# ACT's order in the slot where the value product ends: result copy first, exponent second

**Trace summary.** The page is one execution under the profiler, slowest core; times in us unless marked ns, Lnnn a source line. Parts: engine busy times, 40 slices in busy tenths (PEclk is TensorE's granted clock), DMA queues, the critical chain, the costliest instruction groups (busy, mean ns, idle before and its releaser), DMA issues.

```text
span 1603.4 us, 24244 instructions
## 1 busy us (share of the span) xinstructions
PE 1345.0 (84%) x7178; PEld 685.5 (43%) x7178; DVE 1104.5 (69%) x2138; ACT 692.0 (43%) x1695; POOL 729.8 (46%) x967
## 2 busy tenths in 40 slices
PE   4988899889998656677788989879988989889868
PEld 2444344444443324345555445434444444444344
DVE  4444887887888686788987433377777777777645
ACT  3222444454443232556665444354444444444321
POOL 2322776776774330034414322266556566556400
PEclk9989999999999866789989999989999999999979
DMA  6000666656655604100012000067766766766630
GB/s 248 26 30 0 139 116 143 139 114 137 143 112 106 145 10 160 51 1 1 1 47 86 26 27 0 1 125 141 145 128 129 152 130 129 155 130 132 126 69 27
DMA packets 380014, 149.31 MB, mean 93 GB/s; under 512 B 352121, under 2 KB 353785, under 8 KB 379442
## 3 DMA queue, kind: packets, MB, share of 16 engines
q1 hardware_dynamic: 378466, 147.96, 41.6%
q10 hardware_dynamic: 1488, 0.59, 0.1%
HBM read 63.58 MB, written 1.05 MB: 40 GB/s over the span
## 4 chain that ended last, share of the span: by engine, by line
PE 53%; DVE 21%; issue 12%; ACT 7%; POOL 5%; DMA 1%; ACTq 0%; DVEq 0%; POOLq 0%
PE PS L632 11%; PE PS L634 11%; PE PS L633 11%; PE PS L834 6%; PE PS L849 6%; DVE arena L1686 4%; DVE arena L1670 3%; PE PS L649 2%; PE PS L855 2%; POOL arena L1440 2%; POOL arena L1362 2%; PE PS L680 1%; ACT arena L1212 1%; DVE arena L1695 1%; ACT arena L1220 1%
## 5 line engine op out<-in xcount | busy, mean ns | idle before, releaser
L632 PE MATMUL PS<-arena 128*128 128x512 f16 (+6 forms) x1164 | 433.5, 374 | 65.6 <-DVE arena L1826 15.4
L633 PE MATMUL PS<-arena 128*128 128x512 f16 (+6 forms) x1164 | 432.1, 373 | 0.0
L634 PE MATMUL PS<-arena 128*128 128x512 f16 (+6 forms) x1164 | 431.2, 372 | 0.0
L1686 DVE SCALAR_TENSOR_TENSOR arena<-arena 128x512 f16<-128x512 f32 (+1 forms) x256 | 277.3, 1083 | 22.1 <-POOL arena L1440 20.4
L1435 POOL TENSOR_TENSOR arena<-arena 128x1 f32<-128x1 f32 x320 | 136.6, 427 | 289.6 <-DVE arena L1679 288.0
L1212 ACT ACTIVATE arena<-PS,arena 128x768 f32<-128x768 f32 (+1 forms) x192 | 159.2, 829 | 249.2 <-DVE arena L1670 131.5
L834 PE MATMUL PS<-arena 128*128 128x512 f16 x960 | 238.8, 381 | 5.9 <-DMA arena<-arena 5.6
L1362 POOL TENSOR_TENSOR arena<-arena 128x512 f16<-128x512 f32 (+2 forms) x144 | 184.3, 1291 | 77.3 <-ACT arena L1120 41.9
L632 PEld LDWEIGHTS PS<-arena 128*128 128x128 f16 (+3 forms) x1164 | 116.5, 100 | 212.5 <-issue 56.5
L1440 POOL TENSOR_SCALAR arena<-arena 128x512 f16<-128x512 f32 (+1 forms) x256 | 207.2, 809 | 0.1
L1670 DVE TENSOR_REDUCE arena<-PS 128x1 f32<-128x768 f32 (+1 forms) x192 | 165.3, 861 | 60.3 <-PE PS L634 59.7
(11 more groups left out here) (200 smaller groups left out, 1842.6 us busy)
## 6 DMA issues: line engine op xcount, KB each, us to landing
arena<-x_wq SPq DMA_DIRECT2D x16, 1024.0 KB, 6.0
arena<-x_wo SPq DMA_DIRECT2D x16, 1024.0 KB, 6.0
arena<-ctx SPq DMA_DIRECT2D x2, 2048.0 KB, 10.1
arena<-x_wk SPq DMA_DIRECT2D x2, 2048.0 KB, 12.2
arena<-x_wv SPq DMA_DIRECT2D x2, 2048.0 KB, 17.0
arena<-arena SPq DMA_TRANSPOSE x256, 3.7
arena<-f_up SPq DMA_DIRECT2D x1, 4096.0 KB, 14.1
arena<-f_down SPq DMA_DIRECT2D x1, 4096.0 KB, 24.4
```

The source lines that it names most:

```text
L632: pe.matmul(ps, lh, rh, start=first, stop=False)
L633: pe.matmul(ps, lh, rl, start=False, stop=False)
L634: return pe.matmul(ps, ll, rh, start=False, stop=last)
L1686: dve.scalar_tensor_tensor(out=m.split[:, k % 4, 1, :], in0=s.prob[:, prob_ring(a, k), :], scalar=inv[:, k % 4:k % 4 + 1], in1=m.split[:, ...
```

**Timings so far.**

| what | before |
|---|---|
| median of 3 runs (lowest to highest) | 1614.97 us (1606.25 to 1615.01) |
| the profiled execution: its time, its span | 1605.23 us, 1603.4 us |
| PE, DVE, ACT, POOL busy over the span | 1345.0, 1104.5, 692.0, 729.8 us |
| first attention, 200 to 500 us: PE, DVE, ACT busy | 274.34, 246.70, 135.36 us of 300 |
| last attention, 1080 to 1530 us: PE, DVE, ACT busy | 401.74, 325.41, 201.65 us of 450 |
| L1220, the copy: count, median | 64, 587 ns |
| wait for L1220 of DVE L1703; of PE L849 | 52.0 us in 34 times; 41.0 us in 23 times |

**Computes.**

```python
q = (query @ wq)  # 32 heads of 128; L0: rotary embedding on q and k, L3: rms_norm on q and k
k = (key @ wk)    # 8 heads, each shared by 4 query heads
v = (value @ wv)
raw = jnp.einsum('bhqd,bhkd->bhqk', q, k) / scale     # L0: 512 keys, L3: 512 + 256 keys
attn = jax.nn.softmax(raw + mask, axis=-1)
out = jnp.einsum('bhqk,bhkd->bhqd', attn, v)
x = x + jnp.tanh(g) * (out.reshape(bs, sq, -1) @ wo)
```

**Patch.** In ACT's slot the loop with the copy of the result moves ahead of the exponent (or, in a unit slot of the last attention, ahead of the squares). No instruction is added or taken away; the waits of each stay with it.

```diff
                         act.activation(m.Q[0][:, :, k * P:(k + 1) * P], heads(PS[:, BANK_T, :]),
                                        ACT.Identity, scale=qcol[:, 0:1]).then_inc(m.s.un_hi, 1)
+                for j, g, step in a.group_steps(i, n, first, tail):
+                    if step == 3 and m is not None:
+                        act.wait_ge(s.valued, 4 * j + g + 1)
+                        act.activation(m.O[0], heads(PS[:, BANK_O, :]), ACT.Copy).then_inc(s.o_hi, 1)
                 item = None if tail else a.back(i, n, units, tail)
                 if item and item[1] == "tile":
                     k = item[2]
...
                 elif item and a is A3:
                     act.wait_ge(m.s.un_mm, NT * (i + 1) + item[2] + 1)
                     act_squares(act, scores_bank(a, n), item[2] % 2, m.s.un_sq)
-                for j, g, step in a.group_steps(i, n, first, tail):
-                    if step == 3 and m is not None:
-                        act.wait_ge(s.valued, 4 * j + g + 1)
-                        act.activation(m.O[0], heads(PS[:, BANK_O, :]), ACT.Copy).then_inc(s.o_hi, 1)
                 if m is not None:
                     act_convert(act, m, i, n, units and not tail)
```

**After the run.** The edit saved 3.0% of the run time.

The changed kernel takes 1560.27 us (median of 4 runs, 1557.37 to 1561.97), the kernel before 1610.61 us (4 runs, 1604.67 to 1615.01): a ratio of 0.9698 with a 95% interval of 0.9667 to 0.9728, so 3.0% faster. The profiled execution of after took 1561.94 us.

A forecast was written before the change was run, and what follows sets the result against it. TensorE was taken to bound both attentions, busy for nine tenths of either. Of its 62.4 us gap ahead of step 4 about 50 us closes and 42 us is kept: 1615 - 42 = 1573 us, range 1553 to 1599 us.

The forecast's parts named there:

- The 50 us: Ahead of step 4, over 64 groups: about 50 us of TensorE's 62.4 us gap was to close.
- the step that failed: First attention: the 0.59 us copy fits in ACT's 0.91 us idle time; step 4 starts some 1.7 us sooner.
- the step that held: Last attention: the copy ends at 1254.92, before TensorE is through at 1255.75, so the 1.36 us gap closes.
- VectorE's wait: Last attention: the 1.60 us that VectorE waits for the copy shrinks too; no share of the gain was stated.
- What was to come back: Waits elsewhere, by VectorE and register work ahead of step 4, return some of the 50 us; 42 us kept.
- The way to the other side: All 64 slots: exponent behind product and copy, probabilities 0.59 us late, about 1653 us; chance of over 1% slower 0.04.

**Why the prediction was right, and where a step of it was not.**

**The main cause.** Before, ACT's exponent, with its wait for a row maximum, stood between the end of the value product and the copy of its result, and TensorE, the busiest engine, sat idle for that copy, and for register instructions of its own behind it, ahead of step 4, the product with the output weights: 62.4 us in all. With the copy first the gap is 15.9 us. That this wait is the main cause was shown by four kernels with the same instructions, a second copy of the result being put behind the exponent: with step 4 and VectorE both released by the first copy the kernel took 1558.9 us, with step 4 alone made to wait for the second copy 1625.6 us (66.7 us more), with VectorE alone made to wait for it 1582.9 us (24.0 us more). These are the prices of waiting for a copy that comes later than the copy of before did, and not shares of the gain: the first is larger than the whole gain, and goes along with 15.2 us more of matmul time, some of it at the lower clock behind the waits.

**The forecast** was 1573 us, in a range of 1553 to 1599 us; 1560.3 us was measured. Its sum was: 62.4 us of gap, about 50 us of it closed, 42 us kept, taken from 1615 us. The gap closed by 46.5 us. The ratio of 0.9698 on 1610.61 us is a gain of 48.6 us (43.8 to 53.6 us by its interval), and the two profiled spans differ by 43.3 us. So the size kept was a few microseconds too small, and the base was 4.4 us too high: 1615 was the median of three runs, and a fourth brought it to 1610.61 us. The 50 us was not worked out group by group, so that it lies within 4 us of the 46.5 is in part luck.

**First attention: the step that failed.** The prediction had the copy fit into ACT's idle time of 0.91 us before the slot's exponent, and step 4 start some 1.7 us sooner. It read the order of work in the trace of before as if it would stay. Once its gaps closed, TensorE ran further ahead of VectorE's maxima, by 0.70 us in this group. After the change its product ended at 305.09, but ACT was busy with the exponent of the slot *before*, which had itself waited for its maximum and began at 305.28; the copy came at 306.00, and step 4 still waited 0.90 us. Step 4 thus started 1.02 us sooner by this gap, and not 1.7. Over the stage the gap fell from 30.7 to 13.2 us, and the stage became 18.6 us shorter. Of the 13.2 us left, 5.3 stand in six groups like this one, 3.1 in six where the copy ends just as TensorE comes free and its register instructions follow, and 2.9 in one group. With the change in this attention alone the kernel took 1590.3 us beside 1612.6.

**Last attention: the step that held.** The copy was forecast to end before TensorE was through with the work ahead of step 4, and it did: the gap fell from 31.6 to 2.8 us, and the stage became 29.8 us shorter. The row of before that the prediction read put its 1.36 us down to a conversion of weights next in ACT's queue and not to the copy, which the prediction passed over; the copy had ended 0.52 us before step 4 began, and register instructions of TensorE's queue filled that time. With the copy early they ran under the matmuls ahead, and in the same group after the change no gap was left. With the change in this attention alone the kernel took 1575.8 us, beside 1612.6.

**VectorE's wait was given no term of its own.** The prediction named VectorE's 1.60 us wait for the copy, said that it would shrink, and then counted TensorE's gap alone. The wait did shrink (52.0 to 11.7 us over the kernel), and it had a price: with VectorE's low part of the result alone held behind the exponent 24.0 us were lost, while step 4's gap stayed at 17.3 us. The idle time appeared ahead of the scores and the query projections instead (83.3 us beside 66.1 with neither engine held). So a sum over TensorE's gap alone came out near the measured gain only because the same copy released VectorE too: with VectorE still held the kernel gained 29.6 us (1582.9 beside 1612.6). The two prices don't add: with TensorE held already, holding VectorE too cost 9.1 us. Each price is good to some 5 us, as the kernel before spread over 10 us.

**What was to come back.** The prediction expected 8 of the 50 us to return as waits elsewhere, by VectorE and by register work ahead of step 4. Little returned: ahead of the scores and the query projections TensorE's idle time rose from 65.6 to 67.5 us. The span fell by 43.3 us where the gap fell by 46.5, but the profiled execution of before was one of its shorter ones. The register work is in what stayed, not in what came back: of the 15.9 us of gap the trace puts 14.8 down to the copy, and 3.1 of these are the register instructions behind it.

**The way to the other side** was that a copy put first holds up the exponent, for up to 38 us. The effect exists: with both engines made to wait for the copy behind the exponent the kernel took 1634.7 us beside 1607.8 us before, and there an exponent began 0.48 us late, behind the first copy. Beside the kernel before, step 4's gap there is 17.7 us longer (80.1 us beside 62.4) and TensorE's busy time 14.3 us; how much of this is the exponent's delay and how much the second copy's own length stays open. In the changed kernel it costs little: VectorE's wait for the exponents rose by 4.0 us.

The Trainium skill, page Perfetto Trace Analysis, section Optimization Strategy, advises looking for the gaps on the engine being optimized, finding what holds them, and making those dependencies start sooner. This trace agrees: the engine was TensorE, the dependency was a copy of 0.59 us, and starting it sooner took the gap from 62.4 to 15.9 us.

**What to carry to other kernels.**

An engine that is busy for 43% of the span can still set the pace by the order of its queue: a short instruction that the busiest engine waits for should not stand behind one that itself waits for a third engine. When such a wait is moved, count every engine that the result releases and every slot's neighbours in the queue: here holding back a second engine's release alone cost 24 us, and in one attention the copy met the exponent of the slot before. To learn whose wait costs the time, release the two engines from different instructions and keep the instructions the same.

**What was not expected of the hardware.**

The 64 extra copies of 0.62 us, 39.7 us of ACT's time, made the kernel no slower (1558.9 us beside 1560.3) as long as no other engine needed them before two slots later, on an engine that was already busy for 694 us; the same copies with both engines waiting for them went with 1634.7 us. And with TensorE waiting longer at step 4 its matmuls took longer too: 1358.0 us busy beside 1342.8 for the same ones, at a mean granted clock of 0.935 beside 0.943.
